# Projection weights of a gated attention prepared ahead of the first rows, biases added by VectorE, and sixteen idle products at the start

**Profile.** One profiled execution on the slowest core, in us unless ns is written; L12 is line 12 of the kernel. 1 busy time (PEld: TensorE's weight loads), 2 busy tenths in 40 slices (PEclk: granted clock), 3 DMA queues, 4 the chain that ended last, 5 costly groups with the idle time before them and its releaser, 6 DMA issues.

```text
span 127.3 us, 2304 instructions
## 1 busy us (share of the span) xinstructions
PE 110.1 (86%) x722; PEld 91.6 (72%) x722; DVE 81.3 (64%) x375; ACT 63.9 (50%) x165; POOL 55.3 (43%) x105
## 2 busy tenths in 40 slices
PE   0037999999999969998999979999999999999670
PEld 0026647868999959998686957698687768889570
DVE  0379240031598998789999846575369576978961
ACT  4047593267863352057779597496363440350300
POOL 6269930000002894146451993006975154558100
PEclk9999997579999995999999999999999999999998
DMA  2891510000000000000000000000000000000074
GB/s 78 261 261 42 75 8 0 0 0 8 0 0 0 0 3 5 0 0 3 8 0 0 0 0 0 0 5 0 0 0 0 5 3 0 0 0 5 0 196 134
DMA packets 6867, 3.49 MB, mean 27 GB/s; under 512 B 1402, under 2 KB 6792, under 8 KB 6856
## 3 DMA queue, kind: packets, MB, share of 16 engines
q1 hardware_dynamic: 6424, 2.95, 8.5%
q0 software_dynamic: 144, 0.27, 1.8%
q10 hardware_dynamic: 288, 0.13, 0.4%
HBM read 2.30 MB, written 1.05 MB: 26 GB/s over the span
## 4 chain that ended last, share of the span: by engine, by line
PE 67%; DVE 12%; POOL 7%; ACT 5%; issue 3%; DMA 3%; POOLq 0%; DVEq 0%; ACTq 0%
PE ps L638 16%; PE ps L643 15%; PE ps L633 10%; POOL rstd L295 4%; PE ps L732 3%; PE ps L700 3%; PE ps L744 3%; PE ps L745 3%; PE ps L770 3%; DMA xs<-in_L_attn_a_x 3%; DVE st L482 3%; ACT xn L397 3%; DVE xs L509 2%; PE ps L773 2%; PE ps L785 2%
## 5 line engine op out<-in xcount | busy, mean ns | idle before, releaser
L294 POOL TENSOR_SCALAR rstd<-mv 128x4 f32<-128x4 f32 x16 | 3.7, 229 | 52.1 <-DVE mv L487 52.0
L482 DVE BATCH_NORM_STATS2 st<-xs 128x6 f32<-128x128 f32 x64 | 13.8, 278 | 5.8 <-DMA xs<-in_L_attn_a_x 5.7
L295 POOL TENSOR_TENSOR rstd<-rstd,half_neg 128x4 f32<-128x4 f32 x16 | 16.7, 1044 | 1.3
L633 PE MATMUL ps<-ident,xn 128*128 128x128 f32 x32 | 5.8, 312 | 8.8 <-ACT xn L391 8.4
L379 ACT ACTIVATE xT<-ps 128x512 f32<-128x512 f32 x16 | 9.4, 595 | 7.2 <-PE ps L633 7.1
L744 PE MATMUL ps<-wf,xT 128*128 128x128 f32 x64 | 12.5, 277 | 0.0
L745 PE MATMUL ps<-wf,ke 128*128 128x128 f32 x64 | 12.4, 275 | 0.0
L633 PEld LDWEIGHTS ps<-ident,xn 128*128 128x128 f32 x32 | 4.4, 162 | 10.1 <-issue 9.6
L509 DVE SCALAR_TENSOR_TENSOR xs<-ps,rstd,xs_bias 128x128 f32<-128x128 f32 x32 | 8.9, 343 | 3.5 <-PE ps L745 1.9
L318 POOL TENSOR_TENSOR xs_bias<-xs,base_all 128x512 f32<-128x512 f32 x8 | 10.1, 1269 | 1.3 <-DVE xs L516 1.3
L614 DVE SCALAR_TENSOR_TENSOR gated<-gate,ps 128x512 f32<-128x512 f32 x8 | 5.5, 687 | 7.4 <-PE ps L638 7.4
(11 more groups left out here) (137 smaller groups left out, 285.8 us busy)
## 6 DMA issues: line engine op xcount, KB each, us to landing
xs<-in_L_attn_a_x SPq DMA_DIRECT2D x4, 256.0 KB, 4.7
out<-xs SPq DMA_DIRECT2D x4, 256.0 KB, 2.3
wb_in<-in_L_attn_b_Wq SPq DMA_DIRECT2D x1, 128.0 KB
wb_in<-in_L_attn_b_Wk SPq DMA_DIRECT2D x1, 128.0 KB
wb_in<-in_L_attn_b_Wv SPq DMA_DIRECT2D x1, 128.0 KB
wb_in<-in_L_attn_b_Wg SPq DMA_DIRECT2D x1, 128.0 KB
w_out<-in_L_attn_b_Wo POOLq DMA_DIRECT2D x1, 128.0 KB, 2.6
wa_in<-in_L_attn_a_Wv ACTq DMA_DIRECT2D x1, 64.0 KB, 2.6
```

Of the source, the lines that this page charges most:

```text
L295: pool.tensor_tensor(rstd[:, n, t], rstd[:, n, t], half_neg[:, :], ALU.pow).then_inc(rstd_made[n], 1)
L482: dve.bn_stats(st[:, n, i, :], xs[:, i, :]).then_inc(tile_stats, 1)
L633: last = pe.transpose(dst[:, P * t:P * t + P], src(TG * g + t), ident[:, :])
```

**Starting point.**

| what | value |
|---|---|
| time, median of 3 runs | 123.91 us (123.73 to 128.78) |
| span of the profiled execution | 127.3 us |
| TensorE busy | 110.1 us (86%) |
| TensorE weight loads | 91.6 us (72%) |
| VectorE busy | 81.3 us (64%) |
| ScalarE busy | 63.9 us (50%) |
| GpSimd busy | 55.3 us (43%) |
| chain that ended last | TensorE 67%, VectorE 12%, GpSimd 7%, ScalarE 5% |

**Computes.**

```python
x = x + linear_attention(layernorm(x), Wq, Wk, Wv, Wo)          # elu+1 features, 16 heads
x = x + ffn(layernorm(x), base_w, base_b, gate_w, lora_A, lora_B)
x = x + gated_attention(layernorm(x), Wq, bq, Wk, bk, Wv, bv, Wg, bg, Wo, bo)
x = x + ffn(layernorm(x), base_w, base_b, gate_w, lora_A, lora_B)

def gated_attention(h, Wq, bq, Wk, bk, Wv, bv, Wg, bg, Wo, bo):  # D = 256
    q, k, v = h @ Wq + bq, h @ Wk + bk, h @ Wv + bv
    gate = sigmoid(h @ Wg + bg)
    # softmax inside chunks of 128, plus q_i @ (sum over the chunks before of k_j^T v_j)
    return ((local(q, k, v) + cross(q, k, v)) * gate) @ Wo + bo
```

**Change tried.** The weight tensors are loaded by ScalarE's queue from the start. `w_qk`, `w_vg`, `w_lin` and `w_m` stand ahead of `xT0:0` and of `stats0:1`. VectorE, not ScalarE, empties the products of `w_qk` and `w_vg` and adds the q, k and v biases; the gate's bias goes into ScalarE's tanh. The halves of D are the even and the odd columns in place of the first and the last 128. Sixteen products of a tile of ones with itself, whose result nothing reads, come first on TensorE. `centre` is made early on GpSimd; its other constants still hang on stage `w_lin`.

```diff
+IDLE_PRODUCTS = 16
 ORDER = ...
-stats0:0 norm0:0 stats0:1 xT0:0 w_lin:0 norm0:1 k:0 w_ffn:0 q:0 stats0:2 stats0:3 xT0:1 norm0:2 norm0:3
-w_vg:0 w_qk:0 q_feature:0 k:1 k_feature:0 q:1 k_feature:1 kx:0 q_feature:1 xT0:2 kx:1 xT0:3 k:2 q:2 kxT:0
+stats0:0 w_qk:0 norm0:0 w_vg:0 w_lin:0 w_m:0 stats0:1 xT0:0 norm0:1 k:0 w_ffn:0 q:0 stats0:2 stats0:3 xT0:1
+norm0:2 norm0:3 q_feature:0 k:1 k_feature:0 q:1 k_feature:1 kx:0 q_feature:1 xT0:2 kx:1 xT0:3 k:2 q:2 kxT:0
...
-exps0:1 rden:3 lin_out:2 pick0:1 bias1:2 hT0:0 weigh0:1 lin_out:3 ffn_out0:0 stats2:0 w_m:0 xT1:2 xT1:3
+exps0:1 rden:3 lin_out:2 pick0:1 bias1:2 hT0:0 weigh0:1 lin_out:3 ffn_out0:0 stats2:0 xT1:2 xT1:3
...
 # SyncE
+            sp.dma_start(wa_in[:, 2, :], a_wv).then_inc(wa_loaded, 16)
+            sp.dma_start(wa_in[:, 3, :], a_wo).then_inc(wa_loaded, 16)
...
-            for n, w in enumerate((b_wq, b_wk, b_wv, b_wg)):
-                sp.dma_start(wb_in[:, n, :], w).then_inc(wb_loaded, 16)
-            for n, bias in enumerate((b_bq, b_bk, b_bv, b_bg)):
-                sp.dma_start(bias_row[:, n, :], bias.rearrange("(a n) -> a n", a=1)).then_inc(wb_loaded, 16)
+            sp.wait_ge(gate_w_padded, 1)
+            sp.dma_start(wf_in[0:EXPERTS, 1, :], gate_w).then_inc(gate_w_loaded, 16)
 # GpSimd
+            pool.wait_ge(consts_step, 1)
+            pool.tensor_scalar(centre[:, :], ident[:, :], -1.0 / P, None, ALU.add).then_inc(centre_made, 1)
+            pool.dma_start(v_bias[:, 0, :], b_bv.partition_broadcast(P)).then_inc(v_bias_loaded, 16)
             pool.memset(half_neg[:, :], -0.5)
-            settled(pool.memset(wf_in[:, 1, :], 0.0))
-            pool.dma_start(wf_in[0:EXPERTS, 1, :], gate_w).then_inc(gate_w_loaded, 16)
 # ScalarE
-            act.dma_start(wa_in[:, 2, :], a_wv).then_inc(wa_loaded, 16)
-            act.dma_start(wa_in[:, 3, :], a_wo).then_inc(wa_loaded, 16)
+            act.dma_start(wb_in[:, 0, :], b_wq).then_inc(qk_loaded, 16)
+            act.dma_start(wb_in[:, 1, :], b_wk).then_inc(qk_loaded, 16)
+            act.dma_start(qk_bias[:, 0:2], b_bq.rearrange("(p a) -> p a", a=2)).then_inc(qk_bias_loaded, 16)
+            act.dma_start(qk_bias[:, 2:4], b_bk.rearrange("(p a) -> p a", a=2)).then_inc(qk_bias_loaded, 16)
+            act.dma_start(wb_in[:, 2, :], b_wv).then_inc(vg_loaded, 16)
+            act.dma_start(wb_in[:, 3, :], b_wg).then_inc(vg_loaded, 16)
+            act.dma_start(half_gate_bias[:, :], b_bg.rearrange("(p a) -> p a", a=2)).then_inc(gate_bias_loaded, 16)
...
                     act.activation(gate[:, n % 2, group(n // 2), :], tiles_of("gate", n), ACT.Tanh,
-                                   scale=0.5).then_inc(emptied["gate"], 1)
+                                   bias=half_gate_bias[:, n % 2:n % 2 + 1], scale=0.5).then_inc(emptied["gate"], 1)
 # VectorE
+            dve.memset(idle_rows[:, :], 1.0).then_inc(idle_rows_set, 1)
+            dve.memset(wf_in[:, 1, :], 0.0).then_inc(gate_w_padded, 1)
+            dve.memset(v_bias[:, 1, :], 0.0).then_inc(v_bias_padded, 1)
...
+                elif stage == "w_qk":
+                    dve.wait_ge(filled["w_qk"], 1)
+                    dve.wait_ge(qk_bias_loaded, 32)
+                    dve.scalar_tensor_tensor(w_qkT[:, :, :], qk_bias[:, :].unsqueeze(2).broadcast_to([P, 4, P]),
+                                             BIAS_SHARE, tiles_of("w_qk", 0), ALU.mult,
+                                             ALU.add).then_inc(emptied["w_qk"], 1)
+                elif stage == "w_vg":
...
+                    dve.scalar_tensor_tensor(w_vg[:, :, :].rearrange("p a e -> p (a e)"),
+                                             v_bias[:, :, :].rearrange("p a e -> p (a e)"), BIAS_SHARE,
+                                             bank("w_vg", 0), ALU.mult, ALU.add).then_inc(emptied["w_vg"], 1)
 # TensorE
+            pe.wait_ge(idle_rows_set, 1)
+            for _ in range(IDLE_PRODUCTS):
+                pe.matmul(ps[:, BANKS - 1, 0:P], idle_rows[:, :], idle_rows[:, :], start=True, stop=True)
...
-                    pe.matmul(dst, centre[:, :], wb_in[:, 2:4, :], start=True, stop=False)
-                    pe.matmul(dst, share_row[:, :], bias_row[:, 2:4, :], start=False,
-                              stop=True).then_inc(filled["w_vg"], 1)
+                    wide("w_vg", 0, centre[:, :], wb_in[:, 2:4, :])
...
-                    for half in range(4):
-                        w, rows = half // 2, slice(P * (half % 2), P * (half % 2) + P)
-                        cols = dst[:, P * half:P * half + P]
-                        pe.matmul(cols, wb_in[:, w, rows], centre[:, :], start=True, stop=False)
-                        last = pe.matmul(cols, bias_row[:, w, rows], share_row[:, :], start=False, stop=True)
-                    last.then_inc(filled["w_qk"], 1)
+                    by_tile("w_qk", 0, lambda i: wb_in[:, i // 2, i % 2::2],
+                            lambda i: centre[:, :])
...
-                    wide("gate", n, w_vg[:, 1, P * (n % 2):P * (n % 2) + P], xT[:, group(n // 2), :])
+                    wide("gate", n, w_vg[:, 1, n % 2::2], xT[:, group(n // 2), :])
...
-                    wide("val", n, w_vg[:, 0, P * (n % 2):P * (n % 2) + P], wT[:, group(n // 2), :])
+                    wide("val", n, w_vg[:, 0, n % 2::2], wT[:, group(n // 2), :])
```

More of the change, by code:

```diff
@@ L125, in hybrid_block @@
         wb_in = sb("wb_in", [P, 4, D])
-        bias_row = sb("bias_row", [1, 4, D])
-        share_row = sb("share_row", [1, P])
+        qk_bias = sb("qk_bias", [P, 4])
+        v_bias = sb("v_bias", [P, 2, D])
+        half_gate_bias = sb("half_gate_bias", [P, 2])
         w_vg = sb("w_vg", [P, 2, D])
@@ L138, in hybrid_block @@
         warm = sb("warm", [P, 1])
+        idle_rows = sb("idle_rows", [P, P])
         xs = sb("xs", [P, TILES, P])
@@ L197, in hybrid_block @@
         wf_loaded = sem("wf_loaded")
-        wb_loaded = sem("wb_loaded")
+        qk_loaded = sem("qk_loaded")
+        vg_loaded = sem("vg_loaded")
+        qk_bias_loaded = sem("qk_bias_loaded")
+        v_bias_loaded = sem("v_bias_loaded")
+        v_bias_padded = sem("v_bias_padded")
+        gate_bias_loaded = sem("gate_bias_loaded")
+        gate_bias_halved = sem("gate_bias_halved")
+        gate_w_padded = sem("gate_w_padded")
+        centre_made = sem("centre_made")
         wo_loaded = sem("wo_loaded")
@@ L226, in hybrid_block @@
         dve_step = sem("dve_step")
+        idle_rows_set = sem("idle_rows_set")
         tile_stats = sem("tile_stats")
@@ L297, in constants @@
             def constants():
-                pool.memset(share_row[:, :], BIAS_SHARE)
                 pool.memset(picked[:, :, :, TRUE:TRUE + 1], TINY)
                 pool.memset(lg[:, :, :, :, :, :], LOWEST).then_inc(pads_set, 1)
-                pool.tensor_scalar(centre[:, :], ident[:, :], -1.0 / P, None, ALU.add)
                 heads = same_head[:, :].rearrange("p (h c) -> p h c", c=HD)
@@ L309, in constants @@
                                    pattern=[[HD, H], [0, HD]], channel_multiplier=-1).then_inc(consts_step, 1)
-                pool.dma_start(w_out[:, :, :], b_wo.rearrange("(h p) o -> p h o", p=P)).then_inc(wo_loaded, 16)
+                pool.dma_start(w_out[:, :, :], b_wo.rearrange("(p h) o -> p h o", h=2)).then_inc(wo_loaded, 16)
                 pool.dma_start(bo_all[:, :], b_bo.partition_broadcast(P)).then_inc(wo_loaded, 16)
@@ L403, in _ @@
                     copy_out("w_ffn", 0, wf[:, :, :])
[L404 to L407, removed]
                 elif stage == "w_m":
@@ L453, in _ @@
                 elif stage == "gate":
+                    act.wait_ge(gate_bias_halved, 1)
                     act.wait_ge(filled["gate"], n + 1)
                     act.activation(gate[:, n % 2, group(n // 2), :], tiles_of("gate", n), ACT.Tanh,
-                                   scale=0.5).then_inc(emptied["gate"], 1)
+                                   bias=half_gate_bias[:, n % 2:n % 2 + 1], scale=0.5).then_inc(emptied["gate"], 1)
                 elif stage == "softmax":
@@ L559, in _ @@
                     dve.tensor_scalar(nshift[:, t], nshift[:, t], SHIFT, None, ALU.add).then_inc(nshift_made, 1)
+                elif stage == "w_qk":
[5 more added lines that the diff above has]
+                elif stage == "w_vg":
+                    dve.wait_ge(filled["w_vg"], 1)
+                    dve.wait_ge(v_bias_loaded, 16)
+                    dve.wait_ge(v_bias_padded, 1)
+                    dve.scalar_tensor_tensor(w_vg[:, :, :].rearrange("p a e -> p (a e)"),
+                                             v_bias[:, :, :].rearrange("p a e -> p (a e)"), BIAS_SHARE,
+                                             bank("w_vg", 0), ALU.mult, ALU.add).then_inc(emptied["w_vg"], 1)
+                elif stage == "w_m":
+                    dve.wait_ge(gate_bias_loaded, 16)
+                    dve.tensor_scalar(half_gate_bias[:, :], half_gate_bias[:, :], 0.5, None,
```

(25 more changed lines are left out.)

**After the run.** The edit cost 2.6% of the run time.

The change made the kernel slower: 127.36 us (median of 4 runs, 126.40 to 127.83), against 125.02 us for the kernel before (4 runs, 123.73 to 128.78). The ratio is 1.026, 95% interval 1.019 to 1.033: slower, but whether by more than 2% is not settled. Over all its runs the kernel before has executions from 123.5 to 129.1 us, the longer ones with more time at half of TensorE's clock (the mean granted clock goes from 0.998 down to 0.955), and the ratio leaves those long ones out; against the plain median of 125.02 us the loss is 1.9%. The profile shown of before, span 127.3 us, is one of the long ones, so its span beside the 124.6 us of after would mislead.

The account below looks back on a forecast made before the run. TensorE was taken as the bound from first to third group's projection (18.8 us). That third projection comes 8.4 us earlier, less 1.9 us for a clock fall: net 6.5 us, 123.9 - 6.5 = 117.4 us, range 114.2 to 120.8 us.

Parts of the forecast that it names:

- A gain of 6.5 us: Whole kernel: third group's projection 8.4 us earlier, less 1.9 us for a clock fall, taken from 123.9 us.
- everything behind shifted with it: Rest of the kernel behind the head: moves earlier by the same net 6.5 us, giving 117.4 us.
- The strongest way to the other side: Head: clock still low, constants hold group two, gaps; 4 to 5 us delay eats most of 6.7; about 122 us; within 2%: 0.09.
- The failed step: Kernel start: idle products (6 to 8 us), w_qk, w_vg, centring and w_m put the first projection at 13.5 us, 2.4 later.
- the idle products would bring TensorE to the high clock before real rows: Start of TensorE: sixteen idle products should let it reach 2.4 GHz before real rows arrive.
- one fall of the clock: New head: its gaps let the clock fall again for one stretch; 1.9 us taken off the gain.
- The second term that was too small: First to third group's projection: 18.8 less 6.7 leaves 12.1 us, about 6 at the high clock, about 8 with waits.
- 2 us for waits: Between first and third group's projection: waits for later groups' norm chain bring about 6 us to about 8 us.
- its 8.4 us: Third group's projection: starts near 21.5 us in place of 29.91 us, 8.4 us earlier.
- GpSimd's constants: Head, second group: constants, running past 12.33 us before, come ahead of its inverse deviation and hold it; no separate size.

**Why the prediction was wrong.**

**What was forecast.** A gain of 6.5 us, to 117.4 us: the first attention's first projection at 13.5 us, the third group's 8 us behind it at 21.5 us, everything behind shifted with it. Measured: a loss, 127.36 us. The strongest way to the other side that was named ended at 122 us, without a loss.

**The main cause: the early loads and the early order together delay the first projection by 6 us, and that takes back more than the rest of the change gives.** The first projection starts at 17.11 us instead of 11.12 us. With the old order and the old loads, and with idle products and biases off TensorE kept, the kernel took 119.09 us, 4.1% below the kernel before (interval 3.2% to 4.9%), with the first projection at 10.37 us. With the new loads and the old order it took 124.02 us, with the first projection at 14.62 us. With both new it takes 127.36 us. So loads and order together cost 8.3 us, by the medians 4.9 us for the loads and another 3.3 us for the order. The sum is surer than the split: in the traces the third group's projection starts at 20.18, 26.35 and 28.19 us in these three kernels, which puts 6.2 us to the loads and 1.8 us to the order.

That start decides the whole time. From it to the end of the span all eight traces take 96.3 to 96.5 us, or 97.5 to 97.9 us in the four where the granted clock falls to 0.50 once more, between 37 and 52 us. The kernel before and the changed one differ there by at most 0.3 us under the same condition. So the forecast that everything behind the head shifts with it was right, and neither the biases by VectorE nor the even and odd columns cost more than that later.

**The failed step: the start of the first projection was put at 13.5 us, 2.4 us later than before.** It came at 17.11 us, 6 us later. The 13.5 us were a sum of TensorE and VectorE work with every load present. Two things were left out.

- *The loads.* The prediction said nothing of them. It is not ScalarE's queue alone that carries more: the new loads put four weight tensors of 128 KB and the biases on ScalarE's queue, a 128 KB broadcast on GpSimd's, and two further weight tensors ahead of the second to fourth groups of rows on SyncE's. The second group's rows then landed at 10.30 us, against 6.50 us with the old loads, the order of stages being the same in both. Of these 3.8 us, 1.0 us is the later issue behind the two further weights (3.25 in place of 2.29 us), and 2.8 us the longer way from issue to landing (7.05 in place of 4.21 us). Wg landed at 9.70 us, 6.5 us after its issue was done. The Trainium skill, page "DMA: Bandwidth & Descriptors", section "Issuing engines are not separate DMA queues", states that transfers started by different engines run on the same 16 DMA engines and interleave; these landings agree.
- *The length of the chain in order.* All engines walk one list, so VectorE could not centre the first attention's weights until it had emptied w_vg, and w_vg waited for Wg. The centring began at 11.60 us. With w_vg alone moved back it began at 10.03 us, when Wo landed, the first projection at 14.97 us, and the median fell to 124.68 us (121.68 to 126.27). Behind the centring came transposes, a copy, w_m, the rows' transposes and another copy, from 13.00 to 17.11 us.

**The clock.** The forecast that the idle products would bring TensorE to the high clock before real rows was right: w_qk's eight instructions took 1.10 us behind them, against 2.05 us without them. The forecast also allowed one fall of the clock, priced at 1.9 us, and the fall came: TensorE sat idle for 1.24 and for 2.13 us, with one product between, and the granted clock was 0.50 from before 14 us to after 20 us. The first projection took 2.08 us again. With the old loads and order there was no such gap, and the head stayed at 1.00. The Trainium skill, page "TensorE: Matmul & The Clock Gate", section "What's actually happening", says that throttled is the default and that activity releases it; these durations agree. It does not cover all falls here: in the kernel before the clock fell at 20.4 us with TensorE busy and no gap since 11.12 us, in the middle of the bias products of one partition. With the idle products alone added it fell again among them, at 18.6 us; in the kernel of 119.09 us, which has none, it stayed at 1.00 until 38 us. That these products bring the fall is not shown.

The clock's fall is part of the cost, but not the main part. An estimate: the products in the chain from 14.35 to 21.10 us took 6.1 us, and the same groups took 3.6 us at the high clock in the traces with w_vg moved back and with the old order and loads, so the fall cost up to about 2.5 us of the 8.3 us. Without it the traced execution of 126.40 us would come near 123.9 us, no better than the best executions of the kernel before (123.5 us) and far from 119.09 us. The changed kernel without idle products, at 128.47 us, settles nothing here: its recorded clock was 0.995 to 1.000, but its products had the low rate's durations up to about 23 us. The idle products by themselves are a gain: added alone to the kernel before, they gave a ratio of 0.977 (0.968 to 0.986).

**The second term that was too small: from the first to the third group's projection 8 us were forecast.** It took 11.1 us (17.11 to 28.19), partly at the low clock. But even the kernel at 119.09 us, with the head all at 1.00, took 9.8 us (10.37 to 20.18). There ScalarE is in the chain from 11.56 to 18.00 us (features, copies and the norms of two groups at once, 2.40 us). The forecast halved TensorE's time and allowed 2 us for waits; with TensorE faster, ScalarE came next.

**The baseline.** The forecast read its 8.4 us, from 29.91 to 21.5 us, off a long execution (span 127.3 us) and took them from the median of 123.9 us. An execution of 123.92 us has a span of 122.2 us; less the 96.4 us behind the third group's projection, that projection starts near 25.8 us in it, an estimate. With that projection at 21.5 us the kernel would have taken about 119.7 us, not 117.4. So the distance from the forecast to the traced execution (126.40 us, 9.0 us) is 3.6 us for the late first projection, 3.1 us for the stretch behind it and about 2.3 us for this.

**GpSimd's constants.** They were forecast to delay the second group's inverse deviation. They were done at 10.9 us and that inverse deviation could start only at 14.1 us, when its statistics came. This point was wrong and cost nothing, since VectorE was later still.

**What was right.** The idle products and the biases off TensorE, with nothing else moved into the way, are together a real gain: 119.09 us, ratio 0.959. That this lies near the forecast of 117.4 us is partly luck: the third group's projection started at 20.18 us, earlier than the 21.5 us forecast, while the baseline was wrong by about 2.3 us the other way. The split of the gain between bias products and idle products is known only roughly: idle products alone made the median 1.45 us lower (2.3% by the ratio), both together 5.8 us (4.1% by the ratio), each against the kernel before measured with it.

**What stays open.** The order's share was not split further than w_vg; what w_m costs in front of the first rows was not run by itself. Nor was it run which of the new loads costs most, the four weights on ScalarE's queue, the broadcast on GpSimd's or the two weights ahead of the rows on SyncE's. The clock's fall and the late start come together in the changed kernel, and no run had the one without the other with its idle products in place, so the clock's 2.5 us stays an estimate.

**What to carry to other kernels.**

Work that fills an idle engine at the start is free only if its data are there: write down when each load lands, and which later stage of any in-order engine stands behind the one that waits. Weights that nothing needs yet, loaded ahead of later rows or beside them, push these rows back: here the second group's by 3.8 us. Take the row and the time that it is taken from out of executions of the same length. Test the parts of such a change apart: here two of them together gained 4.1% and the other two together cost 7%.

**What the runs showed that was not expected.**

- The same program of one core varied by 4.6% (123.46 to 129.09 us over the 24 runs of the kernel before), in step with the mean granted clock (0.998 to 0.955). Idle products do not end this by themselves: with them alone added the runs still went from 121.5 to 125.9 us. The kernel with a full head, no bias products and no fall before 38 us went from 118.4 to 119.7 us.
- The granted clock reads 1.00 until its first recorded fall, even where instructions run at the 1.2 GHz duration: eight instructions of w_qk took 2.05 us at 5.2 us into the kernel without idle products, and 1.10 us in the changed kernel, behind them. Early in an execution, judge by durations.
- A product of one partition cost as much as a full one: in the kernel before, the one-partition halves of w_qk took 0.41 us beside 0.42 us for the full halves, so removing them frees as much of TensorE as removing full products.
